# Early inputs of a decoder layer packed into five transfers on one queue, with the first keys begun on half the channels and six warm-up products for nine

## The chip, the cores and the metric

The kernel runs on the eight cores of one Trainium2 chip. Each core computes 128 of the 1,024 tokens: core 2b + h takes every second token of batch b. The cores exchange nothing. The metric is the device time of the slowest core in microseconds, and the median of several executions counts.

## The reference

One decoder layer with layer norms behind each residual. All inputs are float32; x is (4, 256, 256), the context (4, 256, 128).

```python
def diff_attn(query, Wq, Wk, Wv, Wo, ...):        # 16 heads, two maps each, D = 8
    q, k = heads(query @ Wq.T, 2*H, D) * D ** -0.5, heads(query @ Wk.T, 2*H, D)
    v = heads(query @ Wv.T, H, 2*D)
    attn = softmax(q @ k.T + causal).reshape(B, H, 2, T, S)
    out = (attn[:, :, 0] - lam * attn[:, :, 1]) @ v
    return (out * rms(out) * g * (1 - LAMBDA_INIT)).reshape(B, T, E) @ Wo.T
def xattn(x, ctx, Wq, bq, Wk, bk):
    return x @ softmax((ctx @ Wq.T + bq) @ (ctx @ Wk.T + bk).T).T
x = layernorm(x + diff_attn(x, ...))
x = layernorm(x + xattn(x, ctx, ...))
x = layernorm(x + (silu(x @ w_gate.T) * (x @ w_up.T)) @ w_down.T)
```

## The kernel before, in words

There are no loops at run time and no scheduler. Each engine has its program written out by hand as a list of calls, and semaphores connect them; what stands in an engine's list runs in that order.

Every input has its own semaphore in `loaded`, and every load is one DMA of 128 rows, one for each partition. The SyncE block issues fifteen loads one after the other at its start. The ScalarE block issues two, the halves 0 of the key weights `wk_sb` and of the query weights `wq_sb` (names `wk0` and `wq0`), before its table load. `x_tr` is x transposed, with channels on the partitions in two blocks (EB = 2) and 256 tokens in two blocks (TB = 2), so a projection is a sum over two channel blocks.

TensorE starts with `WARM_UP` = 9 products of constants into `warm_bank`, which nobody reads. Then it runs `project_keys(0)`, `project_queries(0)`, `project_queries(1)`, `project_keys(1)`. The number is the half of the output channels, 128 of 256. In float32 each product is run as two array passes with two weight loads, and the trace counts passes. `project_keys` makes for each block of tokens both channel blocks in turn.

VectorE clamps each projected bank into `k_f` or `q_f` (L871), takes what bfloat16 leaves over (`k_r`, `q_r`; L884, L893), and with ScalarE (L394) and GpSimd (L299, L306 to L308) writes these parts stacked into `k_tm` and `q_tm`. TensorE transposes the stacks, `keys_transposed` (L598, four quads) and `queries_transposed` (L609, three groups), and the scores, maxima, exponentials, products with v, both residuals and the feed-forward part follow.

On GpSimd `later_masks` (L314) copies a mask into `mT` and waits for the input `unseen`. It stands ahead of `stack_queries(1)`, `key_parts(2)`, `stack_queries(2)` and `key_parts(3)` in that engine's list. The input `small` holds biases, gains and the lambda vectors, `pick` a selection matrix, `xw` and `ctx_tr` the weights and the tokens of the cross attention.

Of the kernel before, what the change touches and what calls it, by code (L numbers as in the profile page):

```python
# [59 lines left out]

PART_PAIRS = ((0, 0), (0, 1), (1, 0))
COMBINE_STEPS = 5
WARM_UP = 9
# [9 lines left out]
def decoder_layer(nc, xT, x, ctxT, wqT, wkT, wvT, woT, woN, small_in, xwT, wgT, wuT, wdT, unseen_in, pick_in, out):  # L73
    with ExitStack() as ctx:
# [7 lines left out]
        x_tr = sb("x_tr", [P, EB, TB, P])  # L82
        x_tok = sb("x_tok", [P, E])
        ctx_tr = sb("ctx_tr", [P, T])
        wv_sb, wo_sb, wo_by_out = (sb(n, [P, EB, E]) for n in ("wv_sb", "wo_sb", "wo_by_out"))
        wq_sb, wk_sb = (sb(n, [P, 2, EB, P]) for n in ("wq_sb", "wk_sb"))
        small = sb("small", [P, EB + 2 + 4 * D])
        xw_sb = sb("xw_sb", [P, 2, C])
# [5 lines left out]
        seen_late = sb("seen_late", [P, P + P + HALF], BF16)  # L94
        pick_sb = sb("pick_sb", [P, 4, P], BF16)
# [62 lines left out]
        names_in = "x_tr x_tok ctx_tr wq0 wq1 wk0 wk1 wv wo wo_by_out small xw wg wu wd unseen pick".split()  # L158
# [53 lines left out]
        spread_bank = s_bank[:, 0, 0:P]  # L212
        mask_late, mask_early, later = seen_late[:, 0:2 * P], seen_late[:, P:2 * P], seen_late[:, 2 * P:]
# [6 lines left out]
        def own_tokens(e):  # L220

            return x_tr[:, e].rearrange("p a t -> p (a t)")[:, 0::2]
# [32 lines left out]
        def _(sp):  # L255
# [23 lines left out]
        def _(pool):  # L279
# [31 lines left out]
            def later_masks():  # L311
                pool.wait_ge(loaded["unseen"], 16)
# [22 lines left out]
            def gains_scaled():  # L335
                pool.wait_ge(loaded["small"], 16)
                nc.gpsimd.tensor_scalar(g_scaled[:], g_sb[:], HEAD_SCALE, 0.0, ALU.mult, ALU.add).then_inc(g_ready, 1)

            def weights_scaled(e):
                pool.wait_ge(loaded["wo"], 16)  # L340
                pool.wait_ge(loaded["small"], 16)
# [42 lines left out]
        def _(act):  # L384
            def load(dst, src, name):
                act.dma_start(dst, src).then_inc(loaded[name], 16)

            load(wk_sb[:, 0], wkT[:, 0], "wk0")
            load(wq_sb[:, 0], wqT[:, 0], "wq0")

# [821 lines left out]
```

## Time and profile before

| | us |
|---|---|
| median of 3 runs | 53.21 (52.99 to 54.57) |
| the profiled execution | 52.84 |
| its span, slowest core (core 2) | 50.8 |
| spans of the eight cores | 50.0 to 50.8 |
| PE busy in the span | 44.3 (87%) |
| DVE, ACT, POOL busy | 31.7, 23.7, 19.1 |

The span goes from the first to the last instruction of a core. The execution's time is 2.0 us longer than the longest span. PE is TensorE's array, PEld its weight loads, DVE VectorE, ACT ScalarE, POOL GpSimd, SP SyncE; L and a number are a line of the kernel. The share of time in which an engine is busy says little here, since the start of the kernel and its body have different limits.

### The profile page before, as it was taken

To read this page: it belongs to the slowest core of one execution; us is meant where nothing else is said; L and a number is where in the kernel's file an instruction comes from. 1 tells how busy PE (TensorE), PEld (TensorE's weight loads), DVE (VectorE), ACT (ScalarE), POOL (GpSimd) and SP (SyncE) were. 2 spreads that over 40 slices of the span, in tenths; PEclk is the share of its full clock that TensorE was granted. 3 is DMA by queue.
4 is the path that set the end of the run, shared out by engine and by line. 5 is a ranking of instruction groups with operands and counts; after the bars stand their busy time and mean duration, and the time that the engine had idled before them with its cause. 6 is when DMAs were issued, how large, how long until landed. Compare 5 with 4: busy or idle time off the path is not lost.

```text
span 50.8 us, 1124 instructions; the slowest of 8 cores (50.0 to 50.8 us)
## 1 busy us (share of the span) xinstructions
PE 44.3 (87%) x373; PEld 34.6 (68%) x373; DVE 31.7 (62%) x138; ACT 23.7 (47%) x59; POOL 19.1 (38%) x46
## 2 busy tenths in 40 slices
PE   3995879999999999999999999999999999994000
PEld 2330779778898768856967458689999999881000
DVE  2890079998999899969277868103924996104220
ACT  0740067779798998984997332363002800000000
POOL 3990021999949631128002993700060000000500
PEclk9999999999999999999999999999999999999955
DMA  0589479999999999510000000000000000000002
GB/s 0 69 262 293 105 206 226 283 318 348 322 310 271 323 326 293 213 32 13 0 0 6 0 0 0 0 0 0 0 0 13 0 0 0 0 0 0 0 31 78
DMA packets 2598, 5.52 MB, mean 109 GB/s; under 512 B 544, under 2 KB 1696, under 8 KB 2208
## 3 DMA queue, kind: packets, MB, share of 16 engines
q1 hardware_dynamic: 2304, 5.18, 35.2%
q10 hardware_dynamic: 288, 0.26, 1.5%
q8 instruction: 3, 0.05, 0.5%
q14 instruction: 3, 0.02, 0.1%
HBM read 5.31 MB, written 0.13 MB: 107 GB/s over the span
## 4 chain that ended last, share of the span: by engine, by line
PE 76%; DMA 11%; DVE 2%; ACT 2%; POOLq 1%; issue 1%; ACTq 1%; POOL 0%
PE s_bank L701 11%; DMA wq_sb<-wqT 11%; PE t_bank L743 9%; PE t_bank L546 8%; PE s_bank L673 6%; PE s_bank L743 5%; PE t_bank L663 5%; PE t_bank L701 4%; PE t_bank L657 4%; PE t_bank L568 4%; PE s_bank L626 3%; PE t_bank L583 2%; PE s_bank L681 2%; PE s_bank L624 2%; PE t_bank L577 2%; PE t_bank L598 2%
## 5 line engine op out<-in xcount | busy, mean ns | idle before, releaser
L917 DVE CUSTOM_DVE_ANT_0 masked<-s_bank,seen_late 128x128 bf16<-128x128 f32 (+1 forms) x32 | 9.4, 352 | 0.4 <-issue 0.2
L445 ACT ACTIVATE prob<-t_bank 128x384 f32<-128x384 f32 x16 | 6.9, 478 | 0.3 <-PE t_bank L663 0.2
L348 POOL TENSOR_TENSOR rms<-ss,half_power 128x4 f32<-128x4 f32 x4 | 4.0, 1014 | 4.5 <-DVE ss L977 4.5
L663 PE MATMUL t_bank<-mT,pick_sb 128*128 128x384 bf16 x16 | 5.2, 326 | 0.0
L657 PE MATMUL t_bank<-q_tr,k_tr 128*128 128x256 bf16 x16 | 4.4, 275 | 0.1
L779 PE MATMUL s_bank<-const-bfloat16-1.0 128*128 128x512 bf16 x9 | 3.7, 591 | 0.8 <-PEq L1205 0.8
L231 POOL TENSOR_TENSOR maxima<-maxima 128x8 f32<-128x8 f32 x8 | 1.9, 233 | 5.1 <-DVE maxima L917 4.8
L357 POOL TENSOR_TENSOR var<-mv,eps 128x1 f32<-128x1 f32 x1 | 0.2, 189 | 9.3 <-DVE mv L1050 9.3
L701 PE MATMUL s_bank<-wd_sb,hT 128*128 128x256 f32 x16 | 3.6, 379 | 0.0
L658 PE MATMUL t_bank<-q_tr,k_tr 128*128 128x128 bf16 x16 | 3.5, 219 | 0.0
L626 PE MATMUL s_bank<-k_tr,q_tr 128*128 128x256 bf16 x16 | 3.5, 272 | 0.0
L673 PE MATMUL s_bank<-prob,v_sb 128*32 128x256 f32 (+1 forms) x64 | 3.3, 332 | 0.0
L701 PEld LDWEIGHTS s_bank<-wd_sb,hT 128*128 128x128 f32 x16 | 3.0, 190 | 0.4
L624 PE MATMUL s_bank<-k_tr,q_tr 128*128 128x128 bf16 x16 | 3.1, 219 | 0.0
L779 PEld LDWEIGHTS s_bank<-const-bfloat16-1.0 128*128 128x128 bf16 x9 | 1.2, 138 | 2.7 <-issue 2.7
L743 PE MATMUL t_bank<-u_tr,wu_sb 128*128 128x128 f32 x24 | 2.8, 275 | 0.0
L546 PEld LDWEIGHTS t_bank<-wk_sb,x_tr 128*128 128x128 f32 x16 | 1.9, 191 | 1.2 <-DMA x_tr<-xT 1.2
L673 PEld LDWEIGHTS s_bank<-prob,v_sb 128*32 128x32 f32 x64 | 1.7, 109 | 1.6 <-ACT prob L445 0.6
L743 PEld LDWEIGHTS t_bank<-u_tr,wu_sb 128*128 128x128 f32 x24 | 2.8, 192 | 0.0
L546 PE MATMUL t_bank<-wk_sb,x_tr 128*128 128x128 f32 x16 | 2.2, 280 | 0.6 <-DMA wk_sb<-wkT 0.6
L394 ACT ACTIVATE k_tm<-k_f 128x384 bf16<-128x384 bf16 x2 | 1.0, 514 | 3.6 <-DVE k_f L871 3.6
L917 DVE DVE_READ_ACCUMULATOR2_ANT maxima<- 128x1 f32 x32 | 2.6, 82 | 0.0
(142 smaller groups left out, 111.3 us busy)
## 6 DMA issues: line engine op xcount, KB each, us to landing
wg_sb<-wgT SPq DMA_DIRECT2D x1, 1024.0 KB, 10.6
wu_sb<-wuT SPq DMA_DIRECT2D x1, 1024.0 KB, 12.6
wd_sb<-wdT SPq DMA_DIRECT2D x1, 1024.0 KB, 15.5
x_tr<-xT SPq DMA_DIRECT2D x1, 256.0 KB, 4.0
wv_sb<-wvT SPq DMA_DIRECT2D x1, 256.0 KB, 5.9
wo_sb<-woT SPq DMA_DIRECT2D x1, 256.0 KB, 6.5
wo_by_out<-woN SPq DMA_DIRECT2D x1, 256.0 KB, 7.0
wk_sb<-wkT ACTq DMA_DIRECT2D x1, 128.0 KB, 4.3
```

What stands on the lines that cost most here:

```text
L348: nc.gpsimd.tensor_tensor(rms[:, quad], ss[:, quad], half_power[:], ALU.pow).then_inc(rms_ready, 1)
L445: nc.scalar.activation(prob[:, unit].rearrange("p m c -> p (m c)"), st_banks[unit][:, 0:2 * MAP], ACT.Exp, scale=SCALING).then_inc(exp_don ...
L546: mm = nc.tensor.matmul(out_ap, lhsT, rhs, start=(n == 0), stop=(n == len(pairs) - 1))
L624: nc.tensor.matmul(bank[:, 0:P], q_tr[:, head, 0].rearrange("p m i -> p (m i)"), k_tr[:, head, 0], start=True, stop=False, skip_group_chec ...
L626: mm = nc.tensor.matmul(bank[:, P:3 * P], q_tr[:, head, 1].rearrange("p m i -> p (m i)"), k_tr[:, head].rearrange("p b k -> p (b k)"), sta ...
L657: nc.tensor.matmul(to[:, :, 0:TB], k_tr[:, head, 0], q_tr[:, head].rearrange("p a m i -> p m a i"), start=True, stop=False, skip_group_che ...
L663: nc.tensor.matmul(bank, pick_sb[:, head % 4], mT[:, head // 4 % 2].rearrange("p m c -> p (m c)"), start=False, stop=True, skip_group_chec ...
L673: mm = nc.tensor.matmul(to[:, :, queries], v_sb[:, kb, 4 * quad + j], prob[:, 4 * quad + j, :, cols], start=(kb == 0), stop=(kb == 1), ski ...
L701: return nc.tensor.matmul(out_ap, lhsT, rhs, start=start, stop=stop, skip_group_check=True)
L743: mm = nc.tensor.matmul(bank, w[:, e, blk(tile)], u_tr[:, e], start=(e == 0), stop=(e == EB - 1))
L779: nc.tensor.matmul(warm_bank, nc.const_aps.tensor(1.0, [P, P], BF16), nc.const_aps.tensor(1.0, [P, 512], BF16), start=True, stop=True)
L917: ins = nc.vector.tensor_tensor_reduce(masked[:, j, cols], s_bank[:, j, cols], mask, 1.0, LOWEST, ALU.add, ALU.max, maxima[:, pair // 2, l ...
```

## The change

The host packs the inputs that are needed early. `front_in` holds three pieces of 256 KB a core: channel block 0 of x with half 0 of the key weights; channel block 1 of x with half 0 of the query weights; half 1 of both weights. `cross_in` joins the cross attention's weights and the context (256 KB). `misc_in` joins the masks, `small` and `pick` (194 KB). All loads are issued by SyncE. The waits are renamed accordingly. `project_keys` runs over channel blocks outside and token blocks inside, and its half 0 waits for `front1` only ahead of channel block 1. `WARM_UP` is 6. On chip, views of the new tiles take the places of the old ones.

```diff
-WARM_UP = 9
+WARM_UP = 6
@@
-            load(x_tr[:], xT, "x_tr")
-            load(wk_sb[:, 1], wkT[:, 1], "wk1")
-            load(wq_sb[:, 1], wqT[:, 1], "wq1")
-            load(seen_late[:, P:].bitcast(U16), unseen_in, "unseen")
-            load(xw_sb[:], xwT, "xw")
-            load(ctx_tr[:], ctxT, "ctx_tr")
+            for n in range(3):
+                load(front[:, n], front_in[:, n], f"front{n}")
+            load(cross[:], cross_in, "cross")
+            load(misc[:, UNSEEN_AT:], misc_in, "misc")
             load(wv_sb[:], wvT, "wv")
-            load(small[:], small_in, "small")
-            load(pick_sb[:].rearrange("p a k -> p (a k)").bitcast(U16), pick_in, "pick")
             load(wo_sb[:], woT, "wo")
@@
             def later_masks():
-                pool.wait_ge(loaded["unseen"], 16)
+                pool.wait_ge(loaded["misc"], 16)
                 pool.wait_ge(later_zeros, 1)
@@
-            load(wk_sb[:, 0], wkT[:, 0], "wk0")
-            load(wq_sb[:, 0], wqT[:, 0], "wq0")
 
             nc.scalar.activation(first_exp[:], nc.const_aps.tensor(0.0, [P, 1], F32), ACT.Exp)
@@
             def project_queries(half):
 
-                pe.wait_ge(loaded[f"wq{half}"], 16)
-                mm = matmuls(q_banks[half][:, 0:P], [(own_tokens(e), wq_sb[:, half, e]) for e in range(EB)])
+                pe.wait_ge(loaded[("front1", "front2")[half]], 16)
+                mm = matmuls(q_banks[half][:, 0:P], [(own_tokens(e), wq_sb[half][:, e]) for e in range(EB)])
                 mm.then_inc(q_proj, 1)
 
             def project_keys(half):
-                pe.wait_ge(loaded["x_tr"], 16)
-                pe.wait_ge(loaded[f"wk{half}"], 16)
-                for tb in range(TB):
-                    mm = matmuls(k_banks[half][:, blk(tb)],
-                                 [(x_tr[:, e, tb], wk_sb[:, half, e]) for e in range(EB)])
+                pe.wait_ge(loaded[("front0", "front2")[half]], 16)
+                for e in range(EB):
+                    if half == 0 and e == 1:
+                        pe.wait_ge(loaded["front1"], 16)
+                    for tb in range(TB):
+                        mm = nc.tensor.matmul(k_banks[half][:, blk(tb)], x_tr[e][:, tb], wk_sb[half][:, e],
+                                              start=(e == 0 and tb == 0), stop=(e == EB - 1), skip_group_check=True)
                 mm.then_inc(k_proj, 1)
@@
             "front_in": np.ascontiguousarray(np.stack([xT[:, 0], flat(wk[:, 0]), xT[:, 1], flat(wq[:, 0]), flat(wk[:, 1]), flat(wq[:, 1])],
                                                       1).reshape(P, 3, 2, T)),
```

The other waits for `unseen`, `small` and `pick` (on ScalarE ahead of the context's bias, on VectorE ahead of the maxima, on TensorE ahead of the first `pick_sb` product) become waits for `misc`.

SyncE's list of loads before; a row is a DMA with the words of each of its 128 rows in the tile's own type (`x_tr` 2,048 bytes, `seen_late` 384).

```order
L257 DMA x_tr<-xT 128x512
L257 DMA wk_sb<-wkT 128x256
L257 DMA wq_sb<-wqT 128x256
L257 DMA seen_late<-unseen_in 128x192
L257 DMA xw_sb<-xwT 128x256
L257 DMA ctx_tr<-ctxT 128x256
L257 DMA wv_sb<-wvT 128x512
L257 DMA small<-small_in 128x36
L257 DMA pick_sb<-pick_in 128x512
L257 DMA wo_sb<-woT 128x512
```

And now, down to the same transfer of `wo_sb`; `misc` takes 1,552 bytes a row.

```order
L265 DMA front<-front_in 128x512 x3
L265 DMA cross<-cross_in 128x512
L265 DMA misc<-misc_in 128x388
L265 DMA wv_sb<-wvT 128x512
L265 DMA wo_sb<-woT 128x512
```

Ten issues became seven; the masks moved from the fourth place to the fifth, behind four transfers of 256 KB, and `small` and `pick` moved ahead of `wv_sb`.

TensorE's list from the warm-up to the transposes of the first keys, before, with the semaphores that a product waits for.

```order
L779 MATMUL s_bank<-const-bfloat16-1.0 128x512 x9
L546 MATMUL t_bank<-wk_sb,x_tr 128x128 [waits in_wk0,in_x_tr]
L546 MATMUL t_bank<-wk_sb,x_tr 128x128 x3
L546 MATMUL t_bank<-wq_sb,x_tr 128x128 [waits in_wq0]
L546 MATMUL t_bank<-wq_sb,x_tr 128x128 [waits in_wq1]
L546 MATMUL t_bank<-wk_sb,x_tr 128x128 [waits in_wk1,in_x_tr]
L598 MATMUL s_bank<-ident_bf,k_tm 128x128 [waits ident_bf_made,k_stacked0]
```

And now.

```order
L779 MATMUL s_bank<-const-bfloat16-1.0 128x512 x6
L560 MATMUL t_bank<-front 128x128 [waits in_front0]
L560 MATMUL t_bank<-front 128x128 [waits in_front1]
L545 MATMUL t_bank<-front 128x128 [waits in_front1]
L545 MATMUL t_bank<-front 128x128 [waits in_front2]
L560 MATMUL t_bank<-front 128x128 [waits in_front2]
L598 MATMUL s_bank<-ident_bf,k_tm 128x128 [waits ident_bf_made,k_stacked0]
```

The order of the four projections stayed. The first keys now wait twice, once ahead of each pair of products, and three warm-up products are gone.

GpSimd's list around its mask copy, before.

```order
L361 MEMSET mT 128x768
L314 COPY mT<-seen_late 128x4x2x64 [waits later_zeros,in_unseen]
L306 COPY q_tm<-q_f 128x8x24 [waits q_stacked]
L307 COPY q_tm<-q_r 128x8x24
L308 TENSOR_TENSOR q_tm<-q_r 128x8x16
```

And now.

```order
L365 MEMSET mT 128x768
L318 COPY mT<-misc 128x4x2x64 [waits later_zeros,in_misc]
L310 COPY q_tm<-q_f 128x8x24 [waits q_stacked]
L311 COPY q_tm<-q_r 128x8x24
L312 TENSOR_TENSOR q_tm<-q_r 128x8x16
```

Nothing moved there, but the copy that stands ahead of the stacking waits for another transfer.

## Rows read from the trace of the kernel before

**Rows 1.** Cores: span in us and mean granted TensorE clock.

```profile
core 1: 50.6 us, clock 1.000
core 2: 50.8 us, clock 0.977
...
core 5: 50.0 us, clock 0.993
```

**Rows 2.** Chain that ended last, core 2: start us, us, what.

```profile
0.72 0.41 ACTq L386
1.16 5.46 DMA wq_sb<-wqT
6.66 2.10 PE t_bank L546 x16
8.76 0.45 PE s_bank L598 x8
```

**Rows 3.** Timeline of core 2: start us, us, engine, line, operation [idle before <-releaser].

```profile
0.76 3.72 PE L779 MATMUL s_bank<-const-bfloat16-1.0 128*128 128x512 bf16 x9 [0.76 <-PEq L1205]
...
5.10 0.97 PEld L546 LDWEIGHTS t_bank<-wk_sb,x_tr 128*128 128x128 f32 x8 [1.24 <-DMA x_tr<-xT]
5.13 1.13 PE L546 MATMUL t_bank<-wk_sb,x_tr 128*128 128x128 f32 x8 [0.64 <-DMA wk_sb<-wkT]
...
6.29 0.43 DVE L871 TENSOR_SCALAR k_f<-t_bank 128x256 f32<-128x256 f32 x1 [2.37 <-PE t_bank L546]
...
9.04 0.39 PE L609 MATMUL s_bank<-ident_bf,q_tm 128*128 128x128 bf16 x4
```

**Rows 4.** Timeline of core 1.

```profile
0.76 4.00 PE L779 MATMUL s_bank<-const-bfloat16-1.0 128*128 128x512 bf16 x9 [0.76 <-PEq L1205]
...
4.18 1.99 PEld L546 LDWEIGHTS t_bank<-wk_sb,x_tr 128*128 128x128 f32 x8 [0.33 <-DMA x_tr<-xT]
...
6.46 0.42 DVE L871 TENSOR_SCALAR k_f<-t_bank 128x256 f32<-128x256 f32 x1 [2.54 <-PE t_bank L546]
...
8.93 0.33 PE L609 MATMUL s_bank<-ident_bf,q_tm 128*128 128x128 bf16 x3
```

**Rows 5.** Timeline of core 5.

```profile
5.81 0.42 DVE L871 TENSOR_SCALAR k_f<-t_bank 128x256 f32<-128x256 f32 x1 [1.89 <-PE t_bank L546]
...
8.32 0.40 PE L609 MATMUL s_bank<-ident_bf,q_tm 128*128 128x128 bf16 x4
```

**Rows 6.** DMA of core 2: rate in 40 slices; each load's KB, us from issue to landing.

```profile
GB/s 0 69 262 293 105 206 226 283 318 348 322 310 271 323 326 293 213 32 13 0 0 6 0 0 0 0 0 0 0 0 13 0 0 0 0 0 0 0 31 78
...
x_tr<-xT SPq DMA_DIRECT2D x1, 256.0 KB, 4.0
...
wk_sb<-wkT ACTq DMA_DIRECT2D x1, 128.0 KB, 4.3
wk_sb<-wkT SPq DMA_DIRECT2D x1, 128.0 KB, 5.3
wq_sb<-wqT ACTq DMA_DIRECT2D x1, 128.0 KB, 5.5
wq_sb<-wqT SPq DMA_DIRECT2D x1, 128.0 KB, 5.4
...
ctx_tr<-ctxT SPq DMA_DIRECT2D x1, 128.0 KB, 5.6
...
seen_late<-unseen_in SPq DMA_DIRECT2D x1, 48.0 KB, 5.1
```

**Rows 7.** DMA of core 5: KB, us from issue to landing.

```profile
x_tr<-xT SPq DMA_DIRECT2D x1, 256.0 KB, 3.0
...
wk_sb<-wkT ACTq DMA_DIRECT2D x1, 128.0 KB, 3.2
wk_sb<-wkT SPq DMA_DIRECT2D x1, 128.0 KB, 3.6
```

**Rows 8.** Timeline of core 2: GpSimd, and the second group of query transposes.

```profile
7.25 0.61 POOL L314 COPY mT<-seen_late 128x512 bf16<-128x512 bf16 x1 [3.41 <-DMA seen_late<-unseen_in]
...
8.94 0.48 POOL L306 COPY q_tm<-q_f 128x192 bf16<-128x192 bf16 x1 [1.08 <-DVE q_tm L899]
...
10.43 0.69 POOL L299 COPY k_tm<-k_f 128x384 bf16<-128x384 bf16 x1
...
11.16 0.39 PE L609 MATMUL t_bank<-ident_bf,q_tm 128*128 128x128 bf16 x4
```

More of the change, by code:

```diff
@@ L79, in sem @@
             return ctx.enter_context(nc.semaphore(name))
-        x_tr = sb("x_tr", [P, EB, TB, P])
+        front = sb("front", [P, 3, 2, T])
         x_tok = sb("x_tok", [P, E])
-        ctx_tr = sb("ctx_tr", [P, T])
+        cross = sb("cross", [P, 2 * C + T])
         wv_sb, wo_sb, wo_by_out = (sb(n, [P, EB, E]) for n in ("wv_sb", "wo_sb", "wo_by_out"))
-        wq_sb, wk_sb = (sb(n, [P, 2, EB, P]) for n in ("wq_sb", "wk_sb"))
-        small = sb("small", [P, EB + 2 + 4 * D])
-        xw_sb = sb("xw_sb", [P, 2, C])
+        misc = sb("misc", [P, UNSEEN_AT + MISC])
         wg_sb, wu_sb = (sb(n, [P, EB, F]) for n in ("wg_sb", "wu_sb"))
@@ L156, in decoder_layer @@
         t_bank = ctx.enter_context(nc.psum_tensor("t_bank", [P, 4, 512], F32))
-        names_in = "x_tr x_tok ctx_tr wq0 wq1 wk0 wk1 wv wo wo_by_out small xw wg wu wd unseen pick".split()
+        names_in = "front0 front1 front2 x_tok cross wv wo wo_by_out wg wu wd misc".split()
         loaded = {n: sem(f"in_{n}") for n in names_in}
@@ L212, in decoder_layer @@
         spread_bank = s_bank[:, 0, 0:P]
+        x_tr = [front[:, e, 0].rearrange("p (a t) -> p a t", a=TB) for e in range(EB)]
+        wk_sb, wq_sb = ([front[:, place, at].rearrange("p (e c) -> p e c", e=EB) for place, at in places]
+                        for places in (((0, 1), (2, 0)), ((1, 1), (2, 1))))
+        xw_sb, ctx_tr = cross[:, 0:2 * C].rearrange("p (n c) -> p n c", n=2), cross[:, 2 * C:]
+        seen_late = misc[:, 0:SMALL_AT].bitcast(BF16)
+        small = misc[:, SMALL_AT:PICK_AT]
+        pick_sb = misc[:, PICK_AT:].bitcast(BF16).rearrange("p (a k) -> p a k", a=4)
         mask_late, mask_early, later = seen_late[:, 0:2 * P], seen_late[:, P:2 * P], seen_late[:, 2 * P:]
@@ L220, in own_tokens @@
         def own_tokens(e):
-            return x_tr[:, e].rearrange("p a t -> p (a t)")[:, 0::2]
+            return front[:, e, 0, 0::2]
         def upper(words):
@@ L340, in weights_scaled @@
                 pool.wait_ge(loaded["wo"], 16)
[L341 removed]
+                pool.wait_ge(loaded["misc"], 16)
                 nc.gpsimd.tensor_scalar(wo_sb[:, e], wo_sb[:, e], g_sb[:, e:e + 1], HEAD_SCALE,
@@ L416, in context_out @@
                 act.wait_ge(x_proj, 1)
-                act.wait_ge(loaded["small"], 16)
+                act.wait_ge(loaded["misc"], 16)
                 for i in range(2):
@@ L567, in project_v @@
                     pe.wait_ge(q_out, 1)
-                mm = nc.tensor.matmul(v_bank[:, E * i:E * i + E], x_tr[:, e, i], wv_sb[:, e], start=(e == 0), stop=(e == EB - 1))
+                mm = nc.tensor.matmul(v_bank[:, E * i:E * i + E], x_tr[e][:, i], wv_sb[:, e], start=(e == 0), stop=(e == EB - 1))
                 if (i, e) == (TB - 1, EB - 1):
@@ L923, in early_maxima @@
                 if pair == 0:
-                    dve.wait_ge(loaded["unseen"], 16)
+                    dve.wait_ge(loaded["misc"], 16)
                     dve.wait_ge(seen_zeros, 1)
@@ L1190 @@
     }
+    wq, wk = by_half(L0_attn_Wq), by_half(L0_attn_Wk)
+    xw = np.stack([np.asarray(L0_xattn_Wq).T, np.asarray(L0_xattn_Wk).T], 1).reshape(P, 2 * C)
+    small = np.concatenate([
+        np.tile(np.asarray(L0_attn_subln_weight), H).reshape(EB, P).T,
+        np.stack([np.asarray(L0_xattn_bq), np.asarray(L0_xattn_bk)], 1),
+        np.broadcast_to(np.concatenate([np.asarray(a) for a in (
+            L0_attn_lambda_q1, L0_attn_lambda_k1, L0_attn_lambda_q2, L0_attn_lambda_k2)]), (P, 4 * D))], 1)
     per_core = []
```

40 lines of the change are left out of this document (17 added, 23 removed).

## The prediction

> **What bounds the kernel now.** I read the spans of the cores first [rows 1]: 50.8 us on core 2, the profiled one, 50.6 on core 1, 50.0 on core 5. Then the chain that ended last [rows 2]: after the two short DMA issues it is one transfer, the first half of the query weights, for 5.46 us, and from 6.66 us on it is TensorE at nearly every step. The reader is to see that the kernel has two parts: a front in which TensorE waits for data, and a body in which it hardly waits at all. A good mark between them is the start of the first transposes of queries (L609), which needs the first keys and queries projected, clamped and stacked. From that mark to the end it is 50.8 - 9.04 = 41.8 us on core 2, 50.6 - 8.93 = 41.7 on core 1 and 50.0 - 8.32 = 41.7 on core 5 [rows 1, 3, 4, 5]. The body is the same everywhere, so whatever moves the mark moves the span by as much, and only the slowest core counts.
>
> Two things can set the mark. One is the stacking chain on VectorE and ScalarE: from the clamp of the first keys to the mark it is 8.32 - 5.81 = 2.51 us on core 5 and 8.93 - 6.46 = 2.47 on core 1 [rows 4, 5]. The other is TensorE itself: on core 2 the clamp started at 6.29, which would give 8.8, but the projections behind the query weights (2.10 us) and the key transposes (0.45 us) held the array until the mark at 9.04 [rows 2, 3]. Both hang on landings.
>
> **How the landings stand.** On core 2 `x_tr` landed at 0.73 + 4.0 = 4.7 us, the first key weights at 0.72 + 4.3 = 5.0, the other key weights at 1.15 + 5.3 = 6.5, the first query weights at 1.16 + 5.5 = 6.7 (the chain has 6.62), the second at 1.62 + 5.4 = 7.0, the masks at 7.2 and the context at 3.03 + 5.6 = 8.6 [rows 6]. The slices of 1.27 us say how much had moved: 69, 262 and 293 GB/s make 88, 421 and 793 KB by 2.5, 3.8 and 5.1 us. Then one slice has only 105 GB/s, and the transfers that had nearly finished land late, behind it.
>
> **The change, part by part.**
>
> (1) *Warm-up.* Three of nine products go. They run 0.42 us apart (nine fill 3.72 us on core 2, 4.00 on core 1 [rows 3, 4]), so the array is free 1.3 us earlier, at about 3.3 us. Worth nothing on core 2, where data came at 5.0 anyway. On core 1 the products ended near 4.6 and the first keys started there though their weights were loading from 4.18.
>
> (2) *front0*, 256 KB (half of x and half of the first key weights), is as large as `x_tr` and stands in its place, without ScalarE's queue beside it. It should land no later than `x_tr`: 4.7 us on core 2, 3.7 on core 5 [rows 6, 7]. The half of the first keys that it allows is four array passes of the eight (each f32 product is two), 0.5 us, and ends before front1 is there. So it isn't on the path; it only takes four passes out from behind front1.
>
> (3) *front1*, 512 KB in all. No row shows it. Its bounds are the landing of 384 KB (`x_tr` and the first key weights, 5.0 us on core 2) and that of 640 KB (6.5 to 6.7). By the slices 384 KB had moved at 3.7 us and 512 KB at 4.1, 0.4 later, so 0.3 us after the lower bound: 5.3 us on core 2. On core 5 the same bounds are 0.72 + 3.2 = 3.9 and 1.15 + 3.6 = 4.8 [rows 7]; I take 4.3.
>
> (4) *First keys to clamp.* Before: passes from 5.13 to the clamp at 6.29, 1.16 us for eight [rows 3]. Now four follow front1: 0.7 us, clamp at 6.0 instead of 6.29. [...]
>
> (5) *The mark.* Stacking gives 6.0 + 2.5 = 8.5 us. TensorE must be ready: after front1 it has 20 passes. Eight at full speed take 0.97 us between loads (L546 in the same chain: 16 passes plus the start in 2.10), so 20 take 2.4, and 5.3 + 2.4 + 0.5 = 8.2, if front2 is there by 6.3. So 8.5 against 9.04 is a gain of 0.54 us. If front2 (768 KB) comes only when the same bytes came before, at 7.0, the remaining 12 passes end at 8.5 and the transposes at 8.95: a gain of 0.1 only. These two are the ends of this term. I take the better one, 0.5, since 793 KB had moved by 5.1 us and there are three transfers to be finished in place of five.
>
> Why the thin slice came matters here. What the rows show is that the 48 KB masks, 384 bytes a row, issued at 2.08, landed at 7.2 after 5.1 us, on either side of the 105 GB/s [rows 6]. [...]
>
> (6) *misc.* The masks move behind 1,024 KB and become part of 194 KB. GpSimd's `later_masks` waits for them in order, ahead of its stacking (L306). Before it copied at 7.25 for 0.61 us and then idled until 8.94 [rows 8]. Cumulatively misc ends 1,218 KB; before, 1,072 KB landed at 8.6. At that pace misc lands about 8.9, the copy ends at 9.5, and GpSimd's stacking (wanted at 8.94 - 0.5 = 8.4 now) starts 1.1 us late. It takes until 10.43, so 1.5 us; TensorE wants the result at 11.16 [rows 8], now 10.7. Worst case 9.5 + 1.5 = 11.0: 0.3 us of the gain goes back, and key stacking for the third quad follows with the same delay. If the thin slice is gone, misc lands near 7.8 and costs nothing. I charge 0.1. VectorE's maxima and ScalarE's context bias wait for the same transfer, both after 10 us, so they are covered.
>
> (7) *Issues.* SyncE issues 12 loads, not 15, at 0.47 us each, ScalarE none instead of two; ScalarE idles until the first clamp, so that is worth nothing. `wv` is one place earlier in the queue though its byte count is 146 KB higher; it is wanted after 13 us, with over 3 us to spare. The loops of the keys run over channels outside and blocks inside: the same products.
>
> Sum on the profiled execution: -0.5 + 0.1 = -0.4 us on the slowest core. Its own time is 52.84 us, 2.0 over its span, and becomes 52.4; it lies 0.37 under the median of the runs, 53.21. Against the median: **52.8 us**, with 52.4 to 53.1 as this case's own range. A measurement of this kernel can tell about 2%, 1.06 us, from no change; this is 0.8%.
>
> **Rivals.**
>
> *Nothing comes of it (23%).* The bytes arrive at the old pace, front2 at 7.0 or misc at 9: gain 0.1, given back at GpSimd. 53.1 to 53.5. For it: the volume ahead of the mark isn't smaller, and it is a transfer that the chain shows [rows 2]. Against: 128 KB less stand before the first keys' second half than landed by 6.6.
>
> *The array's clock rises later (14%): slower.* [...] On core 1 the first eight passes of the keys still took 1.99 us, on core 2, later in time, all ran at twice the rate, 0.12 us each [rows 3, 4]. So the point at which the clock doubles differs from core to core, and on both the array had worked without a break from 0.76 us to 4.5 or later before. With six products the array is idle from 3.3 us until front0, and again between its four passes and front1: on a core where the rise doesn't come in time the 20 passes go at 0.22 us, 4.4 us in place of 2.4, and the transposes at 0.9 instead of 0.45. The mark is then 5.3 + 4.4 + 0.9 = 10.6 at worst, +1.5 us; with the rise half-way some +0.7. One such core of eight is enough. It decides as soon as the idle time before 5.3 us keeps the clock low past about 7 us. Taken at +1.2: 54.4 us, range 53.7 to 55.2. Against it: on core 2 the idle stretch of about 0.6 us before 5.13 did no harm.
>
> [...]
>
> *Everything lands as on core 5 (13%).* front1 at 4.3 on all cores, clamp at 5.4, mark at 7.9: -1.1 us, 52.1 us or a little under. For it: the queue is no longer shared, and core 5 had x at 0.73 + 3.0 = 3.7 [rows 7]. Against: the spread of core 2 is there with all eight cores loading.
>
> **How the numbers follow.** Forecast 50%, no effect 23%, late clock 14%, early landings 13%. Faster by over 2% (under 52.15) is most of the last case: 0.12. Slower by over 2% (over 54.27) is over half of the clock's: 0.09. Within: 0.79. The range 52.1 to 54.0 leaves out the clock case's upper part and a piece of the early case.
>
> **What would show it.** In the profile after: L609 first at 8.4 to 8.6 on the slowest core and 41.7 us from there to the end; front1 landed by 5.3 and front2 by 6.5; no slice near 100 GB/s at 5 us; GpSimd's mask copy by 8.5 and L306 right behind VectorE. Wrong if the L560 passes follow at 0.21 us past 7 us, if L545 waits for front2, or if the second group of query transposes waits for GpSimd.

## The result: slower by 4.6%, and the profile after

| | before | after |
|---|---|---|
| median of 4 executions side by side, us | 53.10 (52.90 to 54.57) | 55.45 (55.41 to 55.48) |
| ratio | | 1.0457 [1.0429, 1.0484] |
| the profiled execution, us | 52.84 | 55.47 |
| its span, slowest core | 50.8 (core 2) | 53.4 (core 0) |
| PE busy in the span | 44.3 | 46.5 |

The forecast was 52.8 us, no change that can be measured; the time is 55.45, outside the range, and the sign was wrong too. (Ratios here count only executions within 1.5% of their kernel's fastest; executions near 58 us in which a die ran at a mean granted clock of 0.84, as five of the six with twelve warm-up products did, are left out everywhere below, and those of the kernel before at 54.1 to 54.9 us have a paragraph of their own.)

I read the cores first, as in [rows 1]: the span in us and the mean granted clock.

```profile
core 0: 53.4 us, clock 0.994
core 1: 51.4 us, clock 0.983
core 2: 51.6 us, clock 0.981
core 3: 52.2 us, clock 0.984
core 4: 52.2 us, clock 0.992
core 5: 51.3 us, clock 0.981
core 6: 53.3 us, clock 1.000
core 7: 51.8 us, clock 0.985
```

Every core is longer than any was before, and they now differ by 2.1 us where they differed by 0.8. So it isn't one mishap on one core. The chain that ended last on core 0 (start us, us, what) answers to [rows 2].

```profile
1.62 6.21 DMA front<-front_in
7.87 1.22 PE t_bank L545 x4
9.10 1.71 PE t_bank L560 x8
10.80 0.85 PE s_bank L598 x8
11.65 0.38 PE s_bank L609 x4
```

It is again one transfer and then TensorE. But the transfer is now `front2`, it lands at 7.83 us, and the key transposes (L598) take 0.85 us where they took 0.45. The timeline of core 0 shows why; it answers to [rows 3].

```profile
4.18 2.15 PE L560 MATMUL t_bank<-front 128*128 128x128 f32 x8 [0.70 <-DMA front<-front_in]
...
6.37 0.42 DVE L871 TENSOR_SCALAR k_f<-t_bank 128x256 f32<-128x256 f32 x1 [2.44 <-PE t_bank L560]
...
7.87 1.22 PE L545 MATMUL t_bank<-front 128*128 128x128 f32 x4 [0.68 <-DMA front<-front_in]
...
8.89 1.92 PE L560 MATMUL t_bank<-front 128*128 128x128 f32 x8
...
10.59 1.06 PE L598 MATMUL s_bank<-ident_bf,k_tm 128*128 128x128 bf16 x8
...
11.45 0.58 PE L609 MATMUL s_bank<-ident_bf,q_tm 128*128 128x128 bf16 x4
```

Eight passes of L560 take 1.92 us at 8.89, so 0.21 us apart, where eight passes were 1.13 us at 5.13 in [rows 3]. The clock doesn't rise before 11.84 us on this core. Core 4 is the control: its clock had risen by 3.64, and all that it shows is the late transfer.

```profile
4.25 1.29 PE L560 MATMUL t_bank<-front 128*128 128x128 f32 x8 [0.77 <-DMA front<-front_in]
...
5.58 0.42 DVE L871 TENSOR_SCALAR k_f<-t_bank 128x256 f32<-128x256 f32 x1 [1.65 <-PE t_bank L560]
...
8.03 0.74 PE L545 MATMUL t_bank<-front 128*128 128x128 f32 x4 [2.02 <-DMA front<-front_in]
...
8.61 1.06 PE L560 MATMUL t_bank<-front 128*128 128x128 f32 x8
...
9.95 0.39 PE L609 MATMUL s_bank<-ident_bf,q_tm 128*128 128x128 bf16 x4
```

The array idles 2.02 us for `front2`, and then needs 9.95 - 7.99 = 1.96 us from the landing to the mark. Core 0 needs 11.45 - 7.83 = 3.62 for the same work. With those two, the slowest core adds up: before, core 2 had its last early weights at 7.0 and the mark 2.04 later, at 9.04 [rows 3, 6]. After, the landing is 0.83 later and the stretch behind it 1.66 longer at half the clock (and 0.08 shorter otherwise): 9.04 + 0.83 - 0.08 + 1.66 = 11.45. The rest of the kernel takes 41.99 us on core 0, 41.84 on core 5, against 41.8 and 41.7 before.

All eight cores of the profiled execution after, in us: the landings (issue plus the time to landing), the first rise of TensorE's clock that the trace records, at which equal passes change their spacing from 0.21 to 0.11, and the first L609.

| core | front0 | front1 | front2 | misc | clock rises | mark | mark to end |
|---|---|---|---|---|---|---|---|
| 0 | 4.14 | 5.07 | 7.83 | 9.96 | 11.84 | 11.45 | 41.99 |
| 1 | 4.15 | 5.03 | 6.76 | 8.40 | 8.77 | 9.61 | 41.84 |
| 2 | 3.54 | 4.63 | 7.66 | 9.61 | 5.31 | 9.62 | 41.97 |
| 3 | 4.21 | 5.04 | 7.44 | 9.69 | 9.54 | 10.34 | 41.86 |
| 4 | 4.20 | 4.79 | 7.99 | 9.90 | 3.64 | 9.95 | 42.27 |
| 5 | 4.04 | 4.71 | 6.87 | 9.22 | 8.41 | 9.50 | 41.84 |
| 6 | 4.09 | 4.82 | 7.57 | 9.93 | 12.32 | 11.18 | 42.15 |
| 7 | 4.02 | 4.75 | 7.08 | 8.44 | 9.36 | 10.06 | 41.77 |

Before, the clock rose between 3.62 and 6.24 us on all eight and the marks were at 8.32 to 9.04. A warning on the profile: its granted clock reads 1.00 on core 0 from 0 to 11.84 us here, although the passes go 0.21 us apart until then and 0.11 from there on; in the first stretch the level is to be read from the spacing of equal instructions.

The DMA page of core 0 answers to [rows 6].

```profile
GB/s 0 153 244 87 197 240 334 313 322 325 319 353 325 321 350 110 0 0 0 12 0 0 0 6 0 0 0 0 0 0 12 0 0 0 0 0 0 0 51 54
```

The thin slice is still there, 87 GB/s, and it came one slice earlier, at 4.0 us: some 204 + 326 = 530 KB had moved (153 and 244 GB/s over slices of 1.34 us), where it had been 793 KB before. `front2`, the last 256 of 768 KB, lies wholly behind it.

So there are two suspects: the clock (fewer warm-up products), and the landing of `front2` (the queue, the packing or the order). A third shows in the time only when these two are out of the way: `misc`, for which GpSimd waits ahead of its stacking.

### The profile page after: what moved, and what is told of

It is laid out like the page before. It is cut to its first block, busy times and chain, and to the rows that moved or that the text cites. A ratio compares the mean times of both kernels' runs of the same rounds, so it can differ in the third digit from the quotient of the medians.

```text
span 53.4 us, 1111 instructions; the slowest of 8 cores (51.3 to 53.4 us)
## 1 busy us (share of the span) xinstructions
PE 46.5 (87%) x370; PEld 37.2 (70%) x370; DVE 31.5 (59%) x138; ACT 23.8 (44%) x59; POOL 18.9 (35%) x46
## 3 DMA queue, kind: packets, MB, share of 16 engines
HBM read 5.31 MB, written 0.13 MB: 102 GB/s over the span
## 4 chain that ended last, share of the span: by engine, by line
PE 75%; DMA 12%; DVE 2%; ACT 2%; SPq 1%; POOLq 1%; issue 1%; POOL 0%
DMA front<-front_in 12%; PE s_bank L701 10%; PE t_bank L743 8%; PE s_bank L673 6%; PE t_bank L545 6%; PE s_bank L743 5%; PE t_bank L663 5%; PE t_bank L701 4%; PE t_bank L657 4%; PE t_bank L569 3%; PE t_bank L560 3%; PE s_bank L626 3%; PE s_bank L598 2%; PE t_bank L583 2%; PE s_bank L681 2%; PE t_bank L577 2%
## 5 line engine op out<-in xcount | busy, mean ns | idle before, releaser
L917 DVE CUSTOM_DVE_ANT_0 masked<-s_bank,misc 128x128 bf16<-128x128 f32 (+1 forms) x32 | 9.4, 354 | 0.4 <-issue 0.2
L663 PE MATMUL t_bank<-mT,misc 128*128 128x384 bf16 x16 | 5.2, 326 | 0.0
L560 PEld LDWEIGHTS t_bank<-front 128*128 128x128 f32 x16 | 3.7, 327 | 1.6 <-DMA front<-front_in 1.6
L560 PE MATMUL t_bank<-front 128*128 128x128 f32 x16 | 4.1, 436 | 0.7 <-DMA front<-front_in 0.7
L871 DVE TENSOR_SCALAR k_f<-t_bank 128x256 f32<-128x256 f32 x2 | 0.8, 424 | 4.4 <-PE t_bank L560 4.4
L779 PE MATMUL s_bank<-const-bfloat16-1.0 128*128 128x512 bf16 x6 | 2.7, 624 | 0.8 <-PEq L1209 0.8
L545 PE MATMUL t_bank<-front 128*128 128x128 f32 x8 | 2.3, 441 | 0.7 <-DMA front<-front_in 0.7
L318 POOL COPY mT<-misc 128x512 bf16<-128x512 bf16 x1 | 0.6, 611 | 6.2 <-DMA misc<-misc_in 6.2
```

The lines of the kernel that those rows point to most:

```text
L545: mm = nc.tensor.matmul(out_ap, lhsT, rhs, start=(n == 0), stop=(n == len(pairs) - 1))
L560: mm = nc.tensor.matmul(k_banks[half][:, blk(tb)], x_tr[e][:, tb], wk_sb[half][:, e], start=(e == 0 and tb == 0), stop=(e == EB - 1), skip ...
L663: nc.tensor.matmul(bank, pick_sb[:, head % 4], mT[:, head // 4 % 2].rearrange("p m c -> p (m c)"), start=False, stop=True, skip_group_chec ...
L917: ins = nc.vector.tensor_tensor_reduce(masked[:, j, cols], s_bank[:, j, cols], mask, 1.0, LOWEST, ALU.add, ALU.max, maxima[:, pair // 2, l ...
```

## The experiments

The kernels below ran in four groups, each with its own executions of the kernel before on the same chip; a ratio is taken within its group. Theory A in the first expected texts is that both suspects are at work. The kernel with nine warm-up products and the packed loads is called the packed kernel with nine.

### The packed kernel with nine warm-up products

```diff
-WARM_UP = 6
+WARM_UP = 9
```

> The changed kernel with nine warm-up products again, all else as changed. Theory A (two causes: the shorter warm-up delays the rise of the array's clock, and front2 lands late on the single queue): the clock rises by 6.6 us on all cores, the L560 passes ahead of front2 follow at 0.12 to 0.21 us and those behind it all at 0.12, and the slowest mark L609 falls from 11.4 to what front2 allows, 8.0 + 12 x 0.12 + 0.5 = 10.0; span 52.2, time 54.2, so 1.2 to 1.4 us of the loss of 2.35 go and about 1.0 stays. Rival B (the clock is all of it): 53.1 or below. Rival C (late landings are all of it, the clock only follows from idle time behind them): 55.3.

Measured: 53.58 us (53.41 to 53.67), ratio 1.0133 [1.0093, 1.0173], between the expected 54.2 and the 53.1 of rival B. Repeated in another group: 53.70 (53.19 to 53.78), 1.0178 [1.0119, 1.0237].

> The changed kernel with nine warm-up products once more, to stand beside the one with fillers on the same chip. 53.5, ratio 1.01 to 1.015; late landings of front2 are then what is left of the loss.

The clock rose at 3.57 to 6.44 us on all eight cores (3.46 to 6.75 in the second), and the marks were at 8.36 to 9.50. The slowest core of the first, core 1:

```profile
0.76 4.00 PE L779 MATMUL s_bank<-const-bfloat16-1.0 128*128 128x512 bf16 x9 [0.76 <-PEq L1209]
...
4.55 1.42 PE L560 MATMUL t_bank<-front 128*128 128x128 f32 x8
...
5.81 0.63 PE L545 MATMUL t_bank<-front 128*128 128x128 f32 x4
...
7.59 0.74 PE L545 MATMUL t_bank<-front 128*128 128x128 f32 x4 [1.15 <-DMA front<-front_in]
...
9.50 0.39 PE L609 MATMUL s_bank<-ident_bf,q_tm 128*128 128x128 bf16 x4
```

On this core one late thing is left, 1.15 us of waiting for `front2`. Three warm-up products are 1.75 to 1.87 us of the 2.4 by the medians, 1.5 to 1.7 by the ratios, and 0.7 to 0.9 us stay with the packed loads.

Those 0.7 to 0.9 aren't `front2`'s alone. On five of the eight cores the chain that ended last begins with `misc`, not with `front2`, in this run and in the repeat, and in the repeat the slowest core, core 2, is one of them:

```profile
2.57 6.62 DMA misc<-misc_in
...
11.24 0.38 POOL q_tm L312
11.66 0.40 PE t_bank L609 x4
```

`misc` landed at 9.19 there, the masks of the kernel before at 6.5 to 7.4. Core 2 of the first run shows the price best: its mark came at 8.36, but the second group of query transposes waited for GpSimd until 11.26, and the core needed 42.56 us behind its mark, where it was 41.5 to 41.8 before.

### The kernel before with six

```diff
-WARM_UP = 9
+WARM_UP = 6
```

> The kernel before with six warm-up products, its seventeen loads unchanged. Theory A: the array idles from 3.3 us to the landing of x at 3.9 to 5.1, so on some core in most executions the clock rises only after 8 us; the slowest core's mark goes from 9.0 to 10.3 or so: 54.4 us. Rival C: nothing delays the landings, so 53.1. A gain (52.8) would come if the rise stayed where it was, since cores whose data landed at 3.9 could begin before 4.6.

Measured: 55.04 us (54.50 to 55.72), ratio 1.0379 [1.0258, 1.0501]. The loads are untouched here, and the clock rises at 8.35, 3.66, 9.57, 8.44, 9.19, 10.13, 4.11 and 3.62 us on cores 0 to 7. Core 5:

```profile
0.76 2.72 PE L779 MATMUL s_bank<-const-bfloat16-1.0 128*128 128x512 bf16 x6 [0.76 <-PEq L1205]
...
5.16 2.05 PE L546 MATMUL t_bank<-wk_sb,x_tr 128*128 128x128 f32 x8 [1.68 <-DMA wk_sb<-wkT]
...
7.00 1.91 PE L546 MATMUL t_bank<-wq_sb,x_tr 128*128 128x128 f32 x8
...
10.73 0.39 PE L609 MATMUL s_bank<-ident_bf,q_tm 128*128 128x128 bf16 x4
```

Taking the three products away costs about as much with either set of loads, as far as the intervals tell. The two halves multiply to 1.0379 x 1.0133 = 1.052, with the measured 1.0457 inside the intervals, so no effect beside the warm-up and the packed loads is needed.

### Fillers in place of the three products

The changed kernel: six products first, one more between the two halves of the first keys, three behind the first queries.

```diff
+            def keep_warm(n): ...  # n products of constants into warm_bank
-            for i in range(WARM_UP): ...
+            keep_warm(WARM_UP)
             project_keys(0)        # half 0: keep_warm(1) ahead of the wait for front1
             project_queries(0)
+            keep_warm(3)
```

> The changed kernel with its six warm-up products, one more product of constants between the two halves of the first keys and three more behind the first queries, where the array waits for front1 and front2. Theory A: what delays the rise of the clock is idle time of the array before front2, not how many products stand ahead of the first keys; with the gaps filled it rises by 7 us on nearly all cores and the time is 53.5 or a little less, as with nine warm-up products, though only six stand at the start. Rival: it is the length of the first unbroken stretch that counts, then 55 or more.

Measured: 54.44 us (53.89, 54.01, 54.87 and 54.92), ratio 1.022 [1.0141, 1.0299] from the lower ones. That lies between the two expected times. In the profiled one seven cores have the clock by 6.14 us. Core 2 has it at 8.59 and its mark at 10.37:

```profile
0.76 2.72 PE L781 MATMUL s_bank<-const-bfloat16-1.0 128*128 128x512 bf16 x6 [0.76 <-PEq L1213]
...
4.11 1.22 PE L561 MATMUL t_bank<-front 128*128 128x128 f32 x4 [0.63 <-DMA front<-front_in]
5.12 0.63 PE L781 MATMUL s_bank<-const-bfloat16-1.0 128*128 128x512 bf16 x1
...
5.55 1.06 PE L561 MATMUL t_bank<-front 128*128 128x128 f32 x4
```

Work in the later gaps brings most of the clock back, but not on every core, and the slowest counts. The gap ahead of `front0` (0.63 us here) is the one that the fillers can't reach and the three products did. That it is what delayed core 2 isn't shown: the other cores had such a gap too and rose early.

### The kernel before with twelve and with ten

```diff
-WARM_UP = 9
+WARM_UP = 12      # in the other kernel: 10
```

> The kernel before with twelve warm-up products. Theory A: nine already bring the clock up by 6.2 us on all cores, so three more only keep the array from the first keys until 5.9 or, where the clock has risen, 5.2 us; the mark on the cores that hang on the second query weights stays, that of cores that began at 4.6 goes up to 9.0 at most: 53.1 to 53.6, ratio 1.00 to 1.01. If idle time between 4.6 and 5.1 had cost clock in the kernel before, it would be faster, 52.7.

Twelve: a single execution of six counts, 53.09 us, beside 52.7 to 53.2 of the kernel before. That shows no gain and little else.

> The kernel before with ten warm-up products for nine. Over the calls so far the kernel before has two groups of times, 52.6 to 53.5 us and, in about a third of its executions, 54.2 to 54.9; in those that were looked at by core, one core is 2 us longer than the rest. Theory (the array idled too long before late first data on that core, so its clock rose late): the tenth product ends 0.4 us later, at about 5.0, and closes that gap, so the upper group gets thinner, one execution in ten or fewer, with the lower group at 53.0 as it was; the median of all executions then falls from 53.2 to 53.0. Rival (the upper group has nothing to do with the gap ahead of the first data): the share of executions at 54.2 to 54.9 stays at a third. Second rival: the product delays the keys on cores whose data is there by 4.6, and the lower group moves up by 0.1 to 0.4 us.

Ten: ratio 1.0021 [0.9994, 1.0049]. Of its ten executions one was at 54.38 and nine were at 52.75 to 53.13. The kernel before had 5 of 16 at 54.1 to 54.4 in this group and 18 of 55 at 54.07 to 54.85 over all groups, none between 53.4 and 54.0. One in ten points the expected way, but with ten executions it isn't told apart from one in three. What that upper group is can be seen in the next experiment.

### Second keys ahead of the second queries, in the kernel before

```diff
-            project_queries(1)
             project_keys(1)
+            project_queries(1)
```

> The kernel before with project_keys(1) ahead of project_queries(1) on TensorE, loads and warm-up unchanged. In the kernel before the second key weights landed 0.6 to 2.1 us before the second query weights, yet TensorE's list asks for the latter first. On cores where it waited for them (1 and 7 in the trace of before) the projections end 0.3 to 0.4 us earlier; the slowest core is often another one, so 52.8 to 53.0, ratio 0.995 to 1.000. Rival: the stacking chain sets the mark everywhere once this wait is gone, and nothing is to be seen.

Measured: ratio 1.0049 [1.0009, 1.0089]. The new order of those two gains nothing. The profiled execution took 54.81 us, and its slow core is the useful part (the other seven have spans of 49.7 to 50.6):

```profile
core 5: 52.8 us, clock 0.983
```

```profile
0.77 4.00 PE L779 MATMUL s_bank<-const-bfloat16-1.0 128*128 128x512 bf16 x9 [0.77 <-PEq L1205]
...
5.63 2.05 PE L546 MATMUL t_bank<-wk_sb,x_tr 128*128 128x128 f32 x8 [0.87 <-DMA wk_sb<-wkT]
...
8.33 1.89 PE L546 MATMUL t_bank<-wk_sb,x_tr 128*128 128x128 f32 x8
...
10.96 0.39 PE L609 MATMUL s_bank<-ident_bf,q_tm 128*128 128x128 bf16 x4
```

Here x landed at 5.33 and the first key weights at 5.50, later than on any core of the kernel before in its profile (3.7 to 4.9 and 4.0 to 5.1). The array idled from 4.77 to 5.63, and with nine products ahead of it the clock still rose only at 10.06. So the late clock isn't new with the change: nine products didn't bring it up here, with the data at 5.33 and 5.50, and six didn't on five cores of the kernel before with six (8.35 to 10.13 us). The executions at 54.1 to 54.9 that were recorded by core have mostly one core at 51.9 to 52.8 and the others at 50 to 51, which fits; their traces were not taken.

### The old loads on one queue

```diff
@@ SyncE, behind x_tr
+            load(wk_sb[:, 0], wkT[:, 0], "wk0")
+            load(wq_sb[:, 0], wqT[:, 0], "wq0")
@@ ScalarE
-            load(wk_sb[:, 0], wkT[:, 0], "wk0")
-            load(wq_sb[:, 0], wqT[:, 0], "wq0")
```

> The kernel before with the first halves of the key and query weights issued by SyncE behind x, so that all loads stand on one queue in order of use; nine warm-up products, no packing. Theory A, queue part: with one queue fewer transfers are in flight before the thin stretch near 5 us, so the second halves of the weights land at 7 to 8 instead of 5.3 to 7.0 and the time is 53.8 to 54.3. Rival D (it is the packing into rows of 2 KB, not the queue): 53.1 to 53.3. Rival E (one queue is as good, order of use helps): 52.8.

Measured: ratio 1.0161 [1.0055, 1.0268], with 53.02, 53.49 and 53.92 us in single executions, mostly under the expected 53.8 to 54.3. The old tiles, the old order of products and nine warm-ups, with one queue for two: about as much as the packed loads lose. In its profiled execution x lands at 3.3 to 4.0 us over the cores and the last early weights, the end of the same 768 KB, at 6.25 to 7.3, where they landed at 5.3 to 7.0 with two queues. This isn't the queue alone: with five early loads in one list SyncE issues the last of them at 2.57 us, where it was 1.62. Which of the two makes it late is not separated. On core 3 the thin slice comes at 3.8 us:

```profile
GB/s 0 56 345 131 209 161 299 299 305 323 308 244 353 308 277 392 174 0 13 0 0 0 6 0 0 0 0 0 0 0 13 0 0 0 0 0 0 0 55 55
```

### The packed loads on two queues

```diff
-            for n in range(3):
+            for n in (0, 2):
                 load(front[:, n], front_in[:, n], f"front{n}")
@@ ScalarE
+            for n in (1,):
+                act.dma_start(front[:, n], front_in[:, n]).then_inc(loaded[f"front{n}"], 16)
```

> The changed kernel with nine warm-up products and with front1 issued by ScalarE instead of SyncE, so front0 and front2 follow on SyncE's queue and front1 stands alone on the other. Theory A: both queues feed the engines before the thin stretch, front2 lands at 5.5 to 7 instead of 6.8 to 8.0, and the time is 53.0 to 53.3. Rival D (the size of the packed transfers or rows is what delays it): as the packed kernel with nine warm-up products, about 54.2.

Measured: ratio 1.0162 [1.0046, 1.0278], with nine warm-ups. In single executions it is 53.47, 53.95, 54.95 and 55.02 us, the ratio being that of the lower ones, and the last two have two cores each at 52.7 to 53.0. The expected 53.0 to 53.3 didn't come. In the profiled one `front2` lands at 5.2 to 5.4 us on cores 1, 2, 5 and 7, but at 6.7 to 7.1 on the other four, and there `front0` (4.5 to 5.1) and `front1` (5.1 to 6.45) are late as well. Cores 1 and 3:

```profile
front<-front_in SPq DMA_DIRECT2D x2, 256.0 KB, 3.6
front<-front_in ACTq DMA_DIRECT2D x1, 256.0 KB, 3.5
```

```profile
front<-front_in SPq DMA_DIRECT2D x2, 256.0 KB, 5.1
front<-front_in ACTq DMA_DIRECT2D x1, 256.0 KB, 5.7
```

Half the cores gain 1.5 us in that landing, half don't, and the slowest is no better than on one queue. In this execution the second queue spreads the landings; it doesn't make the worst earlier. Nor would an earlier `front2` be enough: core 2 had its mark at 7.57 us, 0.75 ahead of the earliest of the kernel before, and still a span of 50.2, since its chain, like that of six of the eight cores, begins with `misc` (landed at 8.16).

### Fewer loads behind front2

```diff
+            sp.wait_ge(loaded["front2"], 16)
             load(cross[:], cross_in, "cross")
```

> One look: the changed kernel with nine warm-up products in which SyncE issues cross and all that follows only when front2 has landed. It asks why front2 lands at 6.4 to 7.5 with a thin stretch between 4 and 5.5 us. If transfers queued behind it hold it up, it lands by 5.6 on most cores. If the thin stretch comes from elsewhere (time since the start, or the volume already moved), it lands at 6.4 or later again on most cores. The span itself is longer, since cross and misc come about 2 us later, and isn't the point.

With nine warm-up products, one execution: 53.67 us. `front2` lands at 5.57 to 6.54 us, some 0.9 earlier than in the packed kernel with nine warm-ups (6.4 to 7.5), which is between the two expected outcomes. Everything behind it is then late, `misc` above all (8.7 to 10.1), which is in the chain of every core, so the spans are 50.6 to 51.7. The rate on core 6 is still thin ahead of the landing:

```profile
GB/s 0 127 313 102 77 95 286 182 171 316 326 348 290 284 299 313 381 245 58 0 0 0 6 0 0 0 0 0 0 0 13 0 0 0 0 0 0 0 24 86
```

By 3.8 us (slices of 1.27 us) some 560 of 786 thousand bytes had moved, and the other 230 took until 6.02. The transfers queued behind `front2` cost it about 0.9 us; they aren't the whole cause, since the rate falls to 102 and 77 GB/s without them.

### All loads 3 us later

```diff
+            sp.wait_ge(later_zeros, 1)
             for n in range(3):
```

> One look: the changed kernel with nine warm-up products in which SyncE issues its first load only after GpSimd's second memset, at 3.8 us, 3.1 us later than now. If the thin stretch belongs to a time after the start, it falls where nothing moves, and front2 lands 4.0 to 4.6 us after its issue; if it belongs to what has been moved or queued, front2 again lands 4.9 to 5.9 us after its issue, and a thin stretch stands between 7 and 8.6 us. The span is about 3 us longer either way.

The semaphore tells of GpSimd's zeros, at 3.8 us. With nine warm-up products, three executions: 57.91, 58.20 and 59.05 us, 4.3 to 5.4 us longer than the packed kernel with nine for loads 3 us later; the first is the profiled one. The thin stretch moves along with the loads (core 0):

```profile
GB/s 0 0 0 101 309 108 217 280 321 358 324 328 334 312 301 343 176 6 0 0 12 0 0 0 6 0 0 0 0 0 0 12 0 0 0 0 0 0 6 94
```

It starts again two slices behind the first bytes, at 7.0 us, and `front2` lands 4.4 to 6.1 us after its issue, much as in the packed kernel with nine warm-ups (4.8 to 5.9). So the stretch goes along with the loads, by what has been moved or queued or by the time since they began, and not with the time since the start of the program. Windows of core 0 (start:end us, busy us of PE, PEld, DVE, ACT, POOL, granted clock, share of DMA, GB/s) show what the clock does:

```profile
3.80:6.80 3.00, 0.96 (x3) 0.06 (x1) 0.12 (x1) 0.00 (x0) 0.04 (x1) 1.00 0.51 173
6.80:10.60 3.80, 2.60 (x16) 2.33 (x17) 2.28 (x9) 1.81 (x4) 0.00 (x0) 0.72 0.78 193
10.60:16.00 5.40, 5.40 (x35) 4.87 (x35) 2.08 (x7) 1.33 (x3) 2.77 (x6) 0.56 1.04 328
```

The array was idle from 4.77 to 7.07 us, and its clock rose at 5.09, within that gap. At 7.07 it ran at full speed, fell to half at 8.51, among the passes that followed (0.72 and 0.56 granted), and got it back only at 15.3. Four more cores (1, 2, 3 and 7) rose at 3.8 to 4.4 and had lost it again by 7.8; on the other three the clock first rose at 10.0 to 13.4. So nine products didn't hold the clock over the gaps of 2.3 to 2.7 us on these five cores, and the loss came 0.1 to 1.4 us after the array had begun to work again.

### The keys wait for both channel halves

```diff
                 pe.wait_ge(loaded[("front0", "front2")[half]], 16)
+                if half == 0:
+                    pe.wait_ge(loaded["front1"], 16)
                 for e in range(EB):
-                    if half == 0 and e == 1:
-                        pe.wait_ge(loaded["front1"], 16)
```

> The changed kernel with nine warm-up products in which the first keys wait for front0 and front1 at once, so the early start on half the channels is gone. Theory A says that the early start is worth little as long as front2 sets the mark: front2 at 6.4 to 7.5 is later than front1 (4.2 to 4.7) plus 12 passes, so 53.5, the same as the packed kernel with nine products (ratio to before 1.013). Rival: the early start had kept the array working and so brought the clock up; without it the idle time from 4.6 on is short anyway, so no difference is expected there either; a time over 54 would speak for it.

Measured over 11 executions, with nine warm-ups: 53.47 us, ratio 1.0079 [1.0047, 1.011], no worse than with the early start. The four passes that the change lets begin early are worth nothing to the time. They aren't wholly idle in one respect: 2 of these 11 executions have a core at 52.3 and 52.8 (54.31 and 54.80 us in all), and in the profiled one that core waited for `front1` until 5.48 and had its clock at 9.30. Of the nine executions with the early start none was above 53.8. That is a hint, with these numbers, not a proof.

## Why the prediction was wrong, point by point

**(1) Warm-up: the step that failed.** The prediction costed the three products by what stands in the span of core 2 and found nothing behind them: the array is free 1.3 us earlier, at a time when no data is there. Their worth was never the work, it was the clock. It had this as its second rival ("one such core of eight is enough"), with a price of 1.2 us, and gave it 14%. Measured, alone: 1.5 to 1.9 us with the packed loads, and +3.8% in the old kernel. It happened on six of eight cores in the profiled execution, and all four executions of the changed kernel have a core at 53.3 us or more.

The chance was too low for a reason that can be named. The evidence against was that an idle stretch of 0.64 us on core 2 had done no harm [rows 3]. But on core 2 the clock had risen at 4.07 us, ahead of that stretch: it is why nine products took 3.72 us there and 4.00 on core 1, where it rose at 6.24 [rows 3, 4]. This gap behind the rise was no evidence on gaps ahead of it. The idle stretch after the change is hardly longer (0.70 us ahead of `front0` on core 0, 0.65 on core 6), but it stands behind six products and ahead of the rise, and another follows ahead of `front2`. The spread of the rises in the trace of before (3.62 to 6.24 us) was the better evidence: on the latest core the clock came 2.7 us ahead of the mark and might as well have come later. The 54.57 among the times before was a hint of it too: it lies in the group that the experiment with the second keys first explains.

In the traces the clock rose at 8.4 to 12.3 us on six cores of the changed kernel with six products, and at 3.5 to 6.8 on all cores of the packed kernel with nine. What releases it isn't shown further: with six products it rose at 3.64 and 5.31 us on cores 4 and 2 all the same.

**(2), (3) front0 and front1: right.** Forecast by 4.7 and at 5.3 or 4.3; measured 3.5 to 4.2, earlier than forecast, and 4.6 to 5.1, between the two values. It was worth nothing, since the end wasn't set there.

**(4) Clamp: right where the clock was right.** Forecast 5.4 to 6.0; measured 5.58 and 5.71 on cores 4 and 2, 6.17 to 6.37 on the six others, which ran their passes at half the rate. No row shows the 1.1 us between front1 at 4.3 and the clamp at 5.4 that the rival with early landings takes; in the changed kernel this stretch was 0.8 and 1.1 us on cores 4 and 2, and 1.3 to 1.5 on the six others. On no core did the clamp set the mark.

**(5) The mark: a term mis-sized, with its worse end not bad enough.** Its bounds were front2 at 6.3 and at 7.0, and the better end was taken; front2 landed at 6.76 to 7.99, past 7.0 on six of the eight cores. The upper bound was the landing of the same 768 KB on two queues. It assumed that the bytes that had moved by then say when a transfer lands, whichever queue it is in. What the rows show is that the thin slice fell behind 793 KB with two queues, and now falls behind 530 with one. Why is open. With the landing of core 4 the prediction's own arithmetic gives its mark: 12 passes and four quads from 7.99 are 9.95. In the packed kernel with nine this term and the next one together cost 0.7 to 0.9 us, against a gain of 0.4 that was forecast for the two.

The prediction saw the masks, in rows of 384 bytes, on either side of the thin slice [rows 6], and expected none near 100 GB/s in the profile after. With the masks in rows of 1,552 bytes the slice has 87 GB/s and comes earlier, at 4.0 us. Those rows were not its cause.

**(6) misc: the wait was foreseen, its price too low.** Landing forecast at 7.8 to 8.9 us; measured 8.40 to 9.96, and 8.2 to 9.2 with nine warm-up products. The charge was 0.1 us, 0.3 at worst. GpSimd's mask copy ran right at the landing, and where the mark was late too (cores 0 and 6) it cost little. On core 4 it is in the chain that ended last:

```profile
2.56 7.34 DMA misc<-misc_in
...
12.07 0.38 POOL q_tm L312
12.49 0.40 PE t_bank L609 x4
```

The second group of query transposes waited for L312 and core 4 needs 42.27 us behind its mark, core 2 41.97, where 41.8 is usual: 0.2 to 0.5 us given back. They aren't the slowest cores, so the time doesn't show it. Where the mark was as early as the prediction had it, the price is larger: core 2 of the packed kernel with nine had its mark at 8.36 and gave back 0.8 us (42.56 behind the mark), so its span was 50.9, beside 50.8 on the slowest core of the kernel before. Even with the clock and `front2` as forecast this term would have eaten nearly all of the gain of 0.5, if this core may stand for the slowest.

**(7) Issues: worth nothing, as said,** and so is the new order of the loops.

**The body and the mark.** From the mark to the end it is 41.8 to 42.0 us on six cores, 42.15 on core 6, whose clock rose 1.1 us behind its mark, and 42.27 on core 4, against 41.5 to 41.8 before.

**The sum.** The rivals were priced one at a time and the clock's took front2 for granted. Both came, and both act on the stretch between `front2` and the mark, so they add: 0.8 for the landing and 1.7 for the clock in the profiled execution. The worst mark of the clock rival was put at 10.6; it was 11.45.

**What the comparison leaves out.** A third of the executions of the kernel before lie at 54.07 to 54.85, and the ratios don't count them. The mean of all 55 is 53.42; the nine of the packed kernel with nine have a mean of 53.59 and none above 53.8. Seen so, the packed loads by themselves lose 0.2 us, not 0.7 to 0.9, and nothing against the 53.63 of the kernel before in the two groups in which both ran: their upper executions are missing, their lower ones are slower. With nine executions that is a hint. The changed kernel loses 2.0 us by that count as well. No kernel that was run is faster than the one before.

**Open:** why the rate goes thin after the first 470 to 870 KB of each core, in the profiles before and after. Without transfers queued behind it `front2` landed about 0.9 us earlier; the slice was there too with the masks in longer rows (87 GB/s), and with the loads 3 us later (108 GB/s at 7.0 us). And how much of the 0.7 to 0.9 us is `front2`'s and how much `misc`'s: no kernel was run with the mask copy behind the stacking. And why the cores of one execution differ by up to 1.2 us in the landing of the same transfer.

## What to carry to other kernels

A product that nobody reads may hold up the clock of everything behind it: three of them were worth 1.5 to 1.9 us here. Before taking it away, read on every core when equal passes change their spacing, and how near to that point the first gap lies; if the latest core has little room, take a late clock for the likely outcome (it came on six of eight cores here), and price it over all work up to the new rise. A gap that did no harm counts as evidence only if the clock had not yet risen when it came (here it had, at 4.07 us, ahead of a gap that ended at 5.13). When a transfer is moved to another queue or place, its landing isn't read off the bytes that had moved by then (the same 768 KB ended at 5.3 to 7.0 us before and at 6.8 to 8.0 after): take the latest landing over all cores and add a margin for the thin stretch, and add up rivals that act on the same stretch. When a transfer moves back, look for the engine whose list waits for it ahead of other work.

## What the runs showed of the hardware that was not expected

- Work that came late didn't bring the clock soon: in the kernel with the second keys first, core 5 ran its passes without a break from 5.63 us, and they went at 0.21 us until 10.06. In the two profiles of the packed kernel with nine the rise came at 3.5 to 6.8 us on all cores.
- With all loads 3 us later, five of eight cores lost a clock that had risen, over idle stretches of 2.3 to 2.7 us, and core 0 lost it 1.4 us after the array had begun to work again (granted 0.72 and then 0.56).
- In the profiles before and after, with eight cores loading, each core has a slice or two at 34 to 206 GB/s after its first 470 to 870 KB, and then 293 to 319 GB/s on average over eight slices, some 10 us.
- With the packed loads on one queue the first transfer landed evenly (front0 at 3.5 to 4.2 us over the cores of the changed kernel); with two queues, in one profile, it came at 3.95 to 5.1, and front2 at 5.2 to 7.1.
